# Moving the key and value projections of a second attention in between the routing steps of a mixture of experts

### What does this kernel compute?

```python
def _L0_ffn_ref(...):                       # x: 1024 tokens after layer norm
    logits = x @ gate_weight.T
    top_val, top_idx = lax.top_k(softmax(logits), 8)
    ...                                     # rerouting of secondary picks by similarity
    order = argsort(rerouted.reshape(-1)); tok = order // 8
    gu = ragged_dot(x[tok], gate_up, group_sizes); gate, up = split(gu)
    y = ragged_dot(silu(gate) * up, down, group_sizes)
    return zeros_like(x).at[tok].add(y * w[:, None])

def _L1_xattn_ref(hidden_states, memory_tokens, ...):
    q = rmsnorm(hidden_states) @ wq.T
    k = memory_tokens @ wk.T                # these two depend on the context alone
    v = memory_tokens @ wv.T
    attn = softmax(where(mask, q k^T * scale, -inf))
    return sigmoid(x @ wg.T) * ((attn @ v) @ wo.T)

x = x + tanh(g_xattn[0]) * _L0_xattn_ref(layernorm(x), ctx, ...)
x = x + tanh(g_ffn[0])   * _L0_ffn_ref(layernorm(x), ...)
x = x + tanh(g_xattn[1]) * _L1_xattn_ref(layernorm(x), ctx, mask, ...)
x = x + tanh(g_ffn[1])   * _L1_ffn_ref(layernorm(x), ...)
```

### What was edited?

The second attention's context of batches 2 and 3 gets slots of its own in the area of the first attention's probabilities and is loaded as soon as that attention's value matmuls are done. Keys use banks 0 to 3 (the score banks) and values banks 6 and 7; the expert counts move to bank 4. TensorE runs the keys of batch 0 ahead of the last batch's transposes, those of batch 1 ahead of its ranks, and the rest behind. ScalarE and VectorE run the splits accordingly, some of them between routing steps. The fourth key store moves ahead of the token loads. The diff:

```diff
--- before.py
+++ after.py
@@ -119,6 +119,7 @@
         parts1 = view(r3, 0, 3072).bitcast(BF16).rearrange("p (r t c k) -> p r t c k", r=2, t=3, c=C)
         resid1 = view(r3, 3072, 2048).rearrange("p (r c k) -> p r c k", r=2, c=C)
         ctx1 = view(r2, 0, 2048).rearrange("p (r c k) -> p r c k", r=2, c=C)
+        ctx_slot = [ctx1[:, b] for b in range(2)] + [view(arena, 22528 + 1024 * r, 1024).rearrange("p (c k) -> p c k", c=C) for r in range(2)]
         gate1 = view(r2, 0, 2048).rearrange("p (t f) -> p t f", t=TT)
         gated1 = view(r3, 2832, 512).rearrange("p (t f) -> p t f", t=QT)
         partsq = view(r3, 3456, 1536).bitcast(BF16).rearrange("p (t c k) -> p t c k", t=3, c=C)
@@ -346,7 +347,7 @@
             if u == B + LATE:
                 return ps[:, 7, :].rearrange("p (c k) -> p c k", c=C), q_parts[:, r, 0], q_resid[:, r], q_parts[:, r]
             if u < B:
-                return ps[:, 4 + 2 * r:6 + 2 * r, :], parts1[:, r, 0], resid1[:, r], parts1[:, r]
+                return ps[:, 2 * r:2 * r + 2, :], parts1[:, r, 0], resid1[:, r], parts1[:, r]
             return ps[:, 2 + r, :].rearrange("p (c k) -> p c k", c=C), q_parts[:, r, 0], q_resid[:, r], q_parts[:, r]
 
 
@@ -473,7 +474,7 @@
                 sp.dma_start(dst, d[src].rearrange("(c p) n -> p c n", p=P)).then_inc(S["ld"], 16)
 
             def load_ctx1(b):
-                sp.dma_start(ctx1[:, b % 2], d["ctx1"][:, b, :].rearrange("(c p) k -> p c k", p=P)).then_inc(ctx1_ld[b % 2], 16)
+                sp.dma_start(ctx_slot[b], d["ctx1"][:, b, :].rearrange("(c p) k -> p c k", p=P)).then_inc(ctx1_ld[b % 2], 16)
 
             def load_weights(n, e, r):
                 sp.dma_start(wgu[:, r], d["gu"][e]).then_inc(w_ld[r], 16)
@@ -484,15 +485,16 @@
 
             load_ctx1(0)
             load_ctx1(1)
+            sp.wait_ge(LAYERS[0]["pv_mm"], B * GROUPS)
+            for b in range(2, B):
+                sp.wait_ge(ctx1_ld[b % 2], 16)
+                load_ctx1(b)
             sp.wait_ge(R["lg_mm"], ROUTES)
             sp.dma_start(wo[:], d["wo1"].rearrange("(c p) n -> p c n", p=P)).then_inc(ld_o, 16)
             for n in range(RING):
                 load_weights(n, n, n)
             store_split(0)
             store_split(1)
-            for b in range(2, B):
-                sp.wait_ge(S["v_mm"], b - 1)
-                load_ctx1(b)
             for r in range(2):
                 sp.wait_ge(s_st[r], 16)
             for r in range(2):
@@ -501,10 +503,10 @@
                 for half in range(2):
                     load_stacks(1, r, half, "k")
             store_split(2)
+            store_split(3)
             sp.wait_ge(R["scat"], 16 * PICKS)
             for n in range(RING):
                 load_tokens(n, n)
-            store_split(3)
             sp.wait_ge(R["passes"], 1)
             with sp.Fori(1, E // RING) as i:
                 for k in range(RING):
@@ -935,50 +937,46 @@
             main(lambda stage: logits(2) if stage == -1 else ranks(2) if stage == -2 else None)
 
 
-            flip_route(ROUTES - 1)
-            logits(ROUTES - 1)
-            ranks(ROUTES - 1)
-
             def counts():
                 pe.wait_ge(R["mask"], ROUTES + 1)
                 for k, m in enumerate((mask, mask_p)):
                     for t in range(TT):
-                        last = pe.matmul(ps[0:1, 2, k * E:(k + 1) * E], onesb[:, 0:1], m[:, t, :], start=(t == 0), stop=(t == TT - 1))
+                        last = pe.matmul(ps[0:1, 4, k * E:(k + 1) * E], onesb[:, 0:1], m[:, t, :], start=(t == 0), stop=(t == TT - 1))
                 last.then_inc(R["cnt_mm"], 1)
 
-
-            def split_bank(u):
-                if u >= 2:
-                    pe.wait_ge(S["r"], u - 1)
-                return 4 + 2 * (u % 2)
-
-            pe.wait_ge(S["ld"], 16 * 4)
             def values1(b):
                 for k in range(KT):
                     if k % 2 == 0 and b:
                         pe.wait_ge(S["v"], 2 * (b - 1) + k // 2 + 1)
                     for c in range(C):
-                        last = pe.matmul(ps[:, k // 2, (k % 2) * D:(k % 2 + 1) * D], ctx1[:, b % 2, c, k * P:(k + 1) * P], wv1[:, c, :],
+                        last = pe.matmul(ps[:, 6 + k // 2, (k % 2) * D:(k % 2 + 1) * D], ctx_slot[b][:, c, k * P:(k + 1) * P], wv1[:, c, :],
                                          start=(c == 0), stop=(c == C - 1))
                 last.then_inc(S["v_mm"], 1)
 
             def keys1(b):
                 pe.wait_ge(ctx1_ld[b % 2], 16 * (b // 2 + 1))
-                bank = split_bank(b)
+                if b >= 2:
+                    pe.wait_ge(S["r"], b - 1)
                 for half in range(C):
                     for c in range(C):
-                        last = pe.matmul(ps[:, bank + half, :], wk1[:, c, half * P:(half + 1) * P], ctx1[:, b % 2, c, :],
+                        last = pe.matmul(ps[:, 2 * (b % 2) + half, :], wk1[:, c, half * P:(half + 1) * P], ctx_slot[b][:, c, :],
                                          start=(c == 0), stop=(c == C - 1))
                 last.then_inc(S["mm"], 1)
 
-            pe.wait_ge(R["lg_read"], 2 * ROUTES)
-            for pair in range(B // 2):
-                keys1(2 * pair)
-                keys1(2 * pair + 1)
-                if pair == 0:
-                    counts()
-                values1(2 * pair)
-                values1(2 * pair + 1)
+            pe.wait_ge(S["ld"], 16 * 4)
+            keys1(0)
+            flip_route(ROUTES - 1)
+            logits(ROUTES - 1)
+            keys1(1)
+            ranks(ROUTES - 1)
+            pe.wait_ge(LAYERS[0]["misc_read"], MISC[0][B - 1, "out"] + 1)
+            values1(0)
+            values1(1)
+            counts()
+            for b in range(2, B):
+                keys1(b)
+            for b in range(2, B):
+                values1(b)
 
             def flip_tokens(n, r, k):
                 for c in range(C):
@@ -1021,6 +1019,7 @@
                         pe.wait_ge(M["y"], n - 3)
                     down(r, k % 2).then_inc(M["y_mm"], 1)
 
+            pe.wait_ge(R["lg_read"], 2 * ROUTES)
             pe.wait_ge(S["r"], B)
             pe.wait_ge(S["v"], 2 * B)
             pe.wait_ge(R["passes"], 1)
@@ -1288,6 +1287,7 @@
 
 
             copy_route(ROUTES - 1)
+            split1_high(0)
             act.wait_ge(R["top"], ROUTES)
             act.activation(exps, top, ACT.Exp).then_inc(R["exps"], 1)
 
@@ -1296,14 +1296,18 @@
                 act.wait_ge(S["v_mm"], b + 1)
                 for i in range(2):
                     act.activation(V1[:, b, 2 * i:2 * i + 2, :, 0:HD],
-                                   ps[:, i, :].rearrange("p (s h f) -> p s h f", s=2, h=NH), ACT.Copy).then_inc(S["v"], 1)
-
-            for pair in range(B // 2):
-                for b in (2 * pair, 2 * pair + 1):
-                    split1_high(b)
-                    split1_mid(b)
-                values1(2 * pair)
-                values1(2 * pair + 1)
+                                   ps[:, 6 + i, :].rearrange("p (s h f) -> p s h f", s=2, h=NH), ACT.Copy).then_inc(S["v"], 1)
+
+            split1_mid(0)
+            split1_high(1)
+            split1_mid(1)
+            values1(0)
+            values1(1)
+            for b in range(2, B):
+                split1_high(b)
+                split1_mid(b)
+            for b in range(2, B):
+                values1(b)
 
             def store(n, i, k):
                 act.wait_ge(M["y"], n + 1)
@@ -1776,7 +1780,10 @@
             route_stats(ROUTES - 1)
             route_norm(ROUTES - 1)
             route_picks(ROUTES - 1)
+            split1_rest(0)
             route_positions(ROUTES - 1)
+            split1_low(0)
+            split1_rest(1)
 
             dve.wait_ge(R["pos"], ROUTES)
             ch.link(dve.tensor_tensor(pairs, oh[:, :, 0:2], oh[:, :, 2:4], ALU.add))
@@ -1788,9 +1795,6 @@
             ch.mark(dve.tensor_tensor(exps, exps, bc(wsum.unsqueeze(2), [P, TT, TOPK]), ALU.mult))
             ch.mark(dve.tensor_scalar(half_tg[:], tg[:, 1:2], 0.5, None, ALU.mult))
 
-            split1_rest(0)
-            split1_low(0)
-            split1_rest(1)
             split1_low(1)
             ch.mark(dve.tensor_copy(idx_kept, idxf))
 
@@ -1805,9 +1809,9 @@
             ch.link(dve.tensor_reduce(wts, same, AX.X, ALU.add))
             dve.wait_ge(R["cnt_mm"], 1)
 
-            ch.link(dve.tensor_scalar(flag[0:1, 0], ps[0:1, 2, E:2 * E], 0.0, None, ALU.is_equal))
-            ch.link(dve.tensor_tensor(flag[0:1, 0], flag[0:1, 0], ps[0:1, 2, 0:E], ALU.mult))
-            ch.link(dve.tensor_scalar(flag[0:1, 1], ps[0:1, 2, 0:E], float(CAP), None, ALU.subtract))
+            ch.link(dve.tensor_scalar(flag[0:1, 0], ps[0:1, 4, E:2 * E], 0.0, None, ALU.is_equal))
+            ch.link(dve.tensor_tensor(flag[0:1, 0], flag[0:1, 0], ps[0:1, 4, 0:E], ALU.mult))
+            ch.link(dve.tensor_scalar(flag[0:1, 1], ps[0:1, 4, 0:E], float(CAP), None, ALU.subtract))
```

### What did one profiled run look like?

The page is one execution under the profiler, slowest core; times in us unless marked ns, Lnnn a source line. Parts: engine busy times, 40 slices in busy tenths (PEclk is TensorE's granted clock), DMA queues, the critical chain, the costliest instruction groups (busy, mean ns, idle before and its releaser), DMA issues.

```text
span 781.7 us, 11944 instructions
## 1 busy us (share of the span) xinstructions
PE 634.7 (81%) x3862; PEld 377.8 (48%) x3862; DVE 504.7 (65%) x1284; ACT 235.0 (30%) x356; POOL 167.4 (21%) x197
## 2 busy tenths in 40 slices
PE   3769488999987567699999999434389899998998
PEld 3344113443544334588888888322133344444555
DVE  5578896878776654255555565556879768774521
ACT  2223205555564012311111111010114456485210
POOL 3073300000037777000000000777730000000000
PEclk9989657999998769899999999755665999999999
DMA  7529296696342259978888888636620686000000
GB/s 208 149 82 161 102 151 238 82 285 135 145 143 101 101 175 270 255 216 264 257 265 263 258 261 267 184 103 157 155 68 18 72 195 90 6 2 1 1 27 28
DMA packets 100588, 116.15 MB, mean 149 GB/s; under 512 B 11480, under 2 KB 91452, under 8 KB 99004
## 3 DMA queue, kind: packets, MB, share of 16 engines
q1 hardware_dynamic: 81084, 86.18, 44.4%
q0 software_dynamic: 6144, 16.79, 7.1%
q10 hardware_dynamic: 13312, 12.59, 5.0%
HBM read 71.19 MB, written 44.04 MB: 147 GB/s over the span
## 4 chain that ended last, share of the span: by engine, by line
PE 44%; DVE 16%; DMA 15%; SPq 12%; issue 5%; POOL 4%; ACT 2%; POOLq 0%; DVEq 0%; ACTq 0%
PE ps L993 7%; SPq L399 7%; DVE r L1620 6%; PE ps L794 6%; DMA arena<-xs_d 6%; PE ps L829 5%; PE ps L810 5%; PE ps L999 4%; PE ps L1118 3%; PE ps L1131 3%; DMA arena<-parts_d 3%; PE ps L986 2%; POOL arena L654 2%; PE ps L857 2%; PE ps L841 2%
## 5 line engine op out<-in xcount | busy, mean ns | idle before, releaser
L1620 DVE TENSOR_REDUCE r<-ps 128x1 bf16<-128x257 f32 (+2 forms) x384 | 172.5, 508 | 36.4 <-PE ps L794 33.4
L1233 ACT ACTIVATE arena<-ps 128x1024 f32<-128x1024 f32 x128 | 131.0, 1023 | 128.5 <-PE ps L810 127.0
L794 PE MATMUL ps<-arena 96*128 96x512 bf16 (+1 forms) x256 | 108.1, 465 | 29.5 <-DVE r L1620 19.6
L654 POOL DMA_INDIRECT arena<-ys_d,arena x64 | 66.4, 1038 | 195.7 <-DMA ys_d<-arena 176.4
L628 POOL DMA_INDIRECT xs_d<-xn,posi x64 | 65.3, 1021 | 148.7 <-issue 148.4
L993 PE MATMUL ps<-arena 128*96 128x192 f32 x512 | 95.7, 330 | 0.1
L829 PE MATMUL ps<-arena 128*17 128x256 f32 x1152 | 89.6, 399 | 4.7 <-ACT r L1242 4.7
L810 PE MATMUL ps<-arena 98*128 98x256 bf16 x512 | 84.3, 291 | 2.9 <-DMA arena<-r 2.9
L993 PEld LDWEIGHTS ps<-arena 128*96 128x96 f32 x512 | 79.4, 165 | 0.8 <-issue 0.4
L794 PEld LDWEIGHTS ps<-arena 96*128 96x128 bf16 (+1 forms) x256 | 25.9, 103 | 86.3 <-DVE r L1620 69.6
L810 PEld LDWEIGHTS ps<-arena 98*128 98x128 bf16 x512 | 46.0, 103 | 44.6 <-issue 28.6
(11 more groups left out here) (212 smaller groups left out, 717.1 us busy)
## 6 DMA issues: line engine op xcount, KB each, us to landing
arena<-parts_d SPq DMA_DIRECT2D x96, 128.0 KB, 5.2
xs_d<-xnT SPq DMA_DIRECT2D x12, 1024.0 KB, 9.8
arena<-in_gu SPq DMA_DIRECT2D x64, 192.0 KB, 3.1
arena<-xs_d SPq DMA_DIRECT2D x64, 192.0 KB, 3.7
ys_d<-arena ACTq DMA_DIRECT2D x64, 192.0 KB, 3.8
arena<-parts_d SPq DMA_DIRECT2D x96, 64.0 KB, 5.5
arena<-in_dn SPq DMA_DIRECT2D x64, 96.0 KB, 3.5
parts_d<-arena SPq DMA_DIRECT2D x6, 768.0 KB, 3.7
```

Of the source, the lines that this page charges most:

```text
L654: pool.indirect_dma_start(yg[:, t % QT, j, :], None, results, bass.IndirectOffsetOnAxis(ap=gidx[:, t, j:j + 1], axis=0), bounds_check=resu ...
L794: pe.matmul(ps[:, 4 + m % 2, :], Qst[b % 2][0:rows, h, t * P:(t + 1) * P], Kst[b % 2][0:rows, h, :], start=True, stop=True).then_inc(A["mx ...
L1233: act.activation(probs[:, n % 8].rearrange("p (a t) q -> p a (t q)", a=2), ps[:, 2 * (n % 2):2 * (n % 2) + 2, :], ACT.Exp, scale=SCALE).th ...
L1620: dve.tensor_reduce(negm[:, b % 2, t, seg, h:h + 1], ps[:, 4 + m % 2, lo:hi], AX.X, ALU.max, negate=True).then_inc(A["mx_red"], 1)
```

### How fast was the old version?

| | |
|---|---|
| median of 3 runs | 782.06 us (781.56 to 789.18) |
| profiled execution | 783.44 us, span 781.7 us |
| mean granted TensorE clock | 0.88 |
| TensorE / VectorE / ScalarE / GpSimd busy | 81% / 65% / 30% / 21% |
| chain that ended last | PE 44%, DVE 16%, DMA 15%, SP's queue 12%, issue 5%, POOL 4% |

### What was predicted before the run?

The prediction took the kernel to wait, where changed, for the experts' first token rows, behind key stores and stack loads. Token loads issued 4.1 us earlier, all else shifting along, gave 782.1 - 4.1 = 778.0 us, range 774.5 to 781.8.

### Faster or slower?

Faster: a run takes 0.59% less time than it did.

The changed kernel took 779.98 us against 784.42 us for the kernel before on the same chips (medians of 14 runs each): a ratio of 0.9941, 95% interval 0.9913 to 0.9969. Taken again against other runs of the kernel before, it gave 0.9935 (0.9896 to 0.9973). The medians differ by 4.4 us; by the two ratios, which leave out the slower runs, it is 4.6 to 5.1 us.

The account below looks back on a forecast made before the run.

Parts of the forecast that it names:

- Routing is not delayed: Last batch's routing: inserted matmuls and subtraction may delay it 2 to 4 us at no cost; GpSimd takes its first pick at 289.78.
- The stack loads begin 4.1 us earlier: Sync queue: second key store at about 293.3 instead of 297.39, so key stack loads start 4.1 us earlier.
- The scatter lands at 313 to 315 and does not hold the tokens: Last scatter before the experts: still ends near 311.4, lands at an estimated 313 to 315, just before the token loads' issue.
- the 315.3 of the forecast: Sync queue: the experts' first token loads issued at about 315.3 instead of 319.33.
- The token loads take 7.43 us as before: Experts' first token rows: landing time taken unchanged at 7.43 us, as context and fourth-store moves roughly cancel.
- Contexts out, fourth store in, roughly cancel: Crowded stretch before the tokens: 1 MB of context loads leaves, the 0.75 MB fourth key store enters; effects roughly cancel.

### Why the forecast time was right, though its path to it was not

The forecast was 778.0 us from 782.1, a saving of 4.1 us. The measured saving is 4.4 us by the medians (784.42 to 779.98) and 4.6 us by the ratio 0.9941 (0.9913 to 0.9969).

**Main cause.** Keys and splits done between the last batch's routing steps bring the first two key stores from 293.9 to 286.2 us. The key stack loads, which need those stores, begin 18.4 to 18.6 us after the last logits' mark (the issue of the second output weights) instead of 25.5. The sync engine's queue is then through with them before the last scatter has landed, so the experts' first token loads wait for the scatter and no longer for the queue, and the transfers ahead of them have more time to drain. With the interleaving alone the token loads were issued 40.5 us after the mark instead of 43.0 and landed in 3.67 us instead of 7.43, 6.3 us in all. That the shorter landing comes of the time to drain is argued: it fits the 2.50 us without any stack loads, but no run changed it by itself. The ratio with the interleaving alone, contexts and fourth store as before, was 0.9884 (0.9839 to 0.9929): it carries the whole saving. With the early contexts alone it was 1.0065 (1.0024 to 1.0105).

**Routing is not delayed: right.** It was said that a delay of up to 4.7 us would cost nothing, as GpSimd still had picks of the batch before to send. In the end there was no delay: the last position was ready at 284.86, after 285.10 before. The step had priced eight key matmuls at 6.05 us; they took 3.81. Behind the output projection TensorE stayed busy, and its granted clock was 0.94 from 268 to 272, when the first eight ran, against 0.50 in the stretch (277 to 283) ahead of them before the change. Over the stretch 270 to 283 it was 0.87 instead of 0.53 (columns: stretch and its length, busy us and instructions of each engine, granted clock, DMA share, GB/s; the changed kernel):

```profile
270.00:283.00 13.00, 10.92 (x48) 6.24 (x47) 9.49 (x32) 3.00 (x5) 10.22 (x10) 0.87 0.59 191
```

**The stack loads begin 4.1 us earlier: mis-sized.** They began 7.0 us earlier (294.82 against 301.85). The second store was expected at about 293.3; the two stores were issued from 286.2 to 290.9, because matmuls, copies and subtractions of both batches fitted into waits of the routing. The seven did not reach the token loads: issued 43.0 us after the mark before, they were issued after 43.5 and 41.2 us in two executions of the changed kernel, because of the next step.

**The scatter lands at 313 to 315 and does not hold the tokens: this step failed.** The queue was free at 315.7, close to the 315.3 of the forecast, as issuing the stack loads took 17.7 us and the two key stores behind them 3.16; but the last scatter took 8.04 us to land, until 319.7, and 5.83 us in a second execution, until 317.6. It also started 1.2 us later than before (311.66 against 310.44). It now ends last. The size was already in the profile before the change: the scatter started at 310.44 landed 6.5 us later, at 316.9, not at 313 to 315. So of the 4.1 us by which the queue was to be ahead, even an unchanged scatter would have let through only 2.4 (319.33 to 316.9). It is slow beside stack loads in flight: with them left out it landed in 2.41 us, and the token loads in 2.50. In the Trainium skill, DMA: Bandwidth & Descriptors, section "Queues, rings and completion order", each DMA engine is said to take turns, a packet at a time, between the queues that have work for it; by that a scatter issued from GpSimd is slowed by the sync engine's loads though it stands in a queue of its own, and 2.41 us without the stack loads against 5.83 to 8.04 with them agrees.

**The token loads take 7.43 us as before: held in one execution, wrong in the other.** They took 7.23 us in one execution and 3.14 in another of the same kernel, and 2.88, 3.67 and 6.76 in three near variants (fourth store put back, interleaving alone, contexts loaded late again). The stack loads were 7 us ahead, the late scatter took back most or all of this, and shorter token loads gave up to 4.3 us. So the experts began 0.3 us later than before in one execution and 6.1 us earlier in the other, counted from the same mark (50.9 and 44.5 against 50.6). The forecast of 4.1 lies between them because two wrong terms, the early scatter and the unchanged token loads, offset each other. That is luck, not knowledge of either.

**Contexts out, fourth store in, roughly cancel: nothing gained by either.** The context loads had been issued while the queue waited for the second key store to land (297.39 + 4.39 = 301.78; the stacks began at 301.85), so moving them freed no time of the queue there: without the new order of the work the stacks began at 25.4 us after the mark, as before. Moving the fourth store back gave 0.9929, inside the interval of the change.

**What stays open.** That the early contexts cost something is measured only in the kernel before (0.65%). In the changed kernel, undoing them gave 0.9916 (0.9882 to 0.9951), and undoing them and the store's new place 0.9884 (0.9839 to 0.9929), both lower than the change but with overlapping intervals. Where such a cost arises no profile shows. Open too is why the same transfers went at 182 GB/s from 305 to 315 in one execution of the changed kernel and at 294 in another.

### What carries over to other kernels?

Work that depends on nothing new can be placed in the waits of a chain of small dependent steps, and pays when its products (here a store that a long series of loads needs) stand early in a queue's program order. Before forecasting what taking a queue off the chain gives, read from the trace when the next waiting thing ends, landing included: here the scatter's landing at 316.9 capped the gain at the token loads' issue at 2.4 us, and it could be read before the change. A transfer that fills a wait of its queue costs nothing there; moving it away gains nothing.

### What did the runs show of the hardware?

- The last indirect scatter of 128 rows landed in 2.41 us with no key stack loads in flight, and in 5.76 to 8.04 us with about 3 MB of them issued by the sync engine in the 17 us or so around it; before the change, with stack loads and no key store in flight beside it, in 6.5 us.
- Token loads of 192 KB landed in 2.50 us without the stack loads, and in 3.14 and 7.23 us in two executions of one and the same kernel.
- In the stretch 305 to 315 of these two executions, with the same instructions and the DMA engines busy throughout, 294 and 182 GB/s were moved.
- TensorE, idle from 310 to 327 in the changed kernel, began the experts at a granted clock of 0.50, the lower of its two levels; the first eight gate and up matmuls took 2.84 us, the same as before the change after 5.2 us of idleness, the next eight 2.15 us instead of 1.73. The length of the idle time does not order the latter: with the fourth store put back they took 1.47 us after 13.1 us of idleness, with the interleaving alone 1.94 after 7.5.
